# Routing stage of a mixture-of-experts layer: other PSUM banks, placing ahead in TensorE's slot, weights scaled on ScalarE

## The diff under test

The matmuls of `rank` write bank 3 in place of bank 7, and `place` has bank 7 to itself, so neither waits for the other any more. The logits of the late groups move from bank 3 to bank 4, which `turn` also uses; `turn` therefore waits for the logits of the group before. `place` stands first in TensorE's slot, ahead of `turn` and `fc1`. The scaling of `w2` moves from GpSimd (four operations in slots 9 to 12) to ScalarE (one operation for each expert and half, two experts a slot, from slot 8 on).

```diff
 @block.gpsimd
-                    def scale_w2(m):
-                        k, e0, e1 = m // 2, (0, EH)[m % 2], (EH, E)[m % 2]
-                        rows_k = w2[:, k, :].rearrange("p (e d) -> p e d", e=E)[:, e0:e1, :]
-                        pool.tensor_tensor(rows_k, rows_k, wmul[:, k, e0:e1].unsqueeze(2).to_broadcast([P, e1 - e0, D]),
-                                           ALU.mult).then_inc(w_scaled, 1)
...
-                        if 0 <= s - 9 < 4:
-                            pool.wait_ge(w2_loaded, 16 * (1 + W2N))
-                            scale_w2(s - 9)
 @block.tensor
                     def turn(n):
                         pe.wait_ge(xn2_made, n + 1)
                         wait(pe, xnT_made, n)
+                        wait(pe, logits_kept, n)
...
-                                last = pe.matmul(bank[:, 3, i * (E + 1):i * (E + 1) + E], xnT[:, k, i * P:(i + 1) * P],
+                                last = pe.matmul(bank[:, 4, i * (E + 1):i * (E + 1) + E], xnT[:, k, i * P:(i + 1) * P],
...
                     def rank(g):
                         pe.wait_ge(seen_made, GT * (g + 1))
                         wait(pe, rank_read, g)
-                        wait(pe, out_kept, g - 3)
-                        pe.matmul(bank[0:E, 7, 64 + g:65 + g], seen[g % 2][:, 0, :], ones[:, 0:1], start=True, stop=True)
+                        pe.matmul(bank[0:E, 3, 64 + g:65 + g], seen[g % 2][:, 0, :], ones[:, 0:1], start=True, stop=True)
...
                     def place(g, h):
                         if h == 0:
-                            wait(pe, rank_read, min(g + 3, GROUPS))
                             wait(pe, out_kept, g)
...
                     for s in range(SLOTS_ALL):
+                        if 0 <= s - 3 < GROUPS:
+                            place(s - 3, 0)
+                            place(s - 3, 1)
                         for n in late_at(s, 1):
                             turn(n)
                         for e in fc1_at(s):
                             fc1(e)
                         if s == GROUPS + 2:
                             spread_blocks()
-                        if 0 <= s - 3 < GROUPS:
-                            place(s - 3, 0)
-                            place(s - 3, 1)
 @block.scalar
+                    def scale_w2(e):
+                        if e == 0:
+                            act.wait_ge(w2_loaded, 16 * (1 + W2N))
+                        for k in range(KD):
+                            of_e = w2[:, k, e * D:(e + 1) * D]
+                            last = act.activation(of_e, of_e, ACT.Copy, scale=wmul[:, k, e:e + 1])
+                        last.then_inc(w_scaled, 1)
...
                         for n in late_at(s, 0):
                             normalise(n)
+                        for e in range(2 * (s - 8), min(E, 2 * (s - 7))):
+                            if s >= 8:
+                                scale_w2(e)
```

More of the change, by code:

```diff
@@ L1665, in rank @@
                         wait(pe, rank_read, g)
-                        wait(pe, out_kept, g - 3)
-                        pe.matmul(bank[0:E, 7, 64 + g:65 + g], seen[g % 2][:, 0, :], ones[:, 0:1], start=True, stop=True)
+                        pe.matmul(bank[0:E, 3, 64 + g:65 + g], seen[g % 2][:, 0, :], ones[:, 0:1], start=True, stop=True)
                         if g == GROUPS - 1:
-                            pe.matmul(bank[0:E, 7, 65 + g:66 + g], seen[0][:, 0, :], ones[:, 0:1], start=True, stop=True)
-                        pe.matmul(bank[:, 7, 0:GT * E], earlier, taken[g % 2].rearrange("p i e -> p (i e)"),
+                            pe.matmul(bank[0:E, 3, 65 + g:66 + g], seen[0][:, 0, :], ones[:, 0:1], start=True, stop=True)
+                        pe.matmul(bank[:, 3, 0:GT * E], earlier, taken[g % 2].rearrange("p i e -> p (i e)"),
                                   start=True, stop=False)
-                        pe.matmul(bank[:, 7, 0:GT * E], ones[:], seen[g % 2][:].rearrange("p i e -> p (i e)"),
+                        pe.matmul(bank[:, 3, 0:GT * E], ones[:], seen[g % 2][:].rearrange("p i e -> p (i e)"),
                                   start=False, stop=True).then_inc(ranked, 1)
@@ L1687, in spread_blocks @@
                         pe.wait_ge(blocks_made, 1)
-                        wait(pe, logits_kept, LATE)
+                        wait(pe, rank_read, GROUPS)
                         pe.matmul(bank[0:COLS, 3, FULL:FULL + 2 * GROUPS + 1], same_expert, blocks_at[:], start=True, stop=True)
@@ L1877, in keep_logits @@
                         dve.tensor_copy(all_logits[:, g * GT:(g + 1) * GT, 0:E],
-                                        bank[:, 3, 0:GT * (E + 1)].rearrange("p (i e) -> p i e", e=E + 1)[:, :, 0:E])\
+                                        bank[:, 4, 0:GT * (E + 1)].rearrange("p (i e) -> p i e", e=E + 1)[:, :, 0:E])\
                            .then_inc(logits_kept, 1)
@@ L1921, in rows @@
                         dve.tensor_tensor(one_row, chosen[s],
-                                          bank[:, 7, 0:GT * E].rearrange("p (i e) -> p i e", e=E).unsqueeze(2)
+                                          bank[:, 3, 0:GT * E].rearrange("p (i e) -> p i e", e=E).unsqueeze(2)
                                           .to_broadcast([P, GT, TOPK, E]), ALU.mult).then_inc(row_step, 1)
                         if g == GROUPS - 1:
-                            dve.tensor_copy(counts_at[:, GROUPS:GROUPS + 1], bank[0:E, 7, 65 + g:66 + g])
-                        dve.tensor_copy(counts_at[:, g:g + 1], bank[0:E, 7, 64 + g:65 + g]).then_inc(rank_read, 1)
+                            dve.tensor_copy(counts_at[:, GROUPS:GROUPS + 1], bank[0:E, 3, 65 + g:66 + g])
+                        dve.tensor_copy(counts_at[:, g:g + 1], bank[0:E, 3, 64 + g:65 + g]).then_inc(rank_read, 1)
                         dve.wait_ge(row_step, 5 * g + 1)
```

## The program it belongs to

```python
x = x + attn(layernorm(x))                       # selective scan over 1024 steps
xt = layernorm(x).reshape(-1, 256)               # 8192 tokens
scores = softmax(xt @ gate_w.T)                  # 15 experts
topk_w, topk_idx = top_k(scores, 3)              # weights normalised to sum 1
h, g = split(xt @ fc1_w[e].T + fc1_b[e])         # 256 + 256, for each expert e
yexp = (gelu(g) * h * geglu_mult[e]) @ fc2_w[e].T + fc2_b[e]
ys = (gelu(gs) * xs * s_geglu_mult) @ s_fc2_w.T + s_fc2_b   # shared expert, width 512
x = x + sum_of_three(topk_w * yexp) + ys
```

## Baseline

| | before |
|---|---|
| median of 3 runs | 1667.57 us (1659.38 to 1671.02) |
| profiled execution | 1667.67 us |
| its span in the trace | 1665.9 us |
| TensorE matmul busy | 1396.7 us (84%) |
| VectorE busy | 1117.4 us (67%) |
| ScalarE busy | 1021.9 us (61%) |
| GpSimd busy | 1043.1 us (63%) |
| moved by DMA | 297.34 MB, mean 178 GB/s |

### Its profile

The page is one execution under the profiler, slowest core; times in us unless marked ns, Lnnn a source line. Parts: engine busy times, 40 slices in busy tenths (PEclk is TensorE's granted clock), DMA queues, the critical chain, the costliest instruction groups (busy, mean ns, idle before and its releaser), DMA issues. The chain is left out here.

```text
span 1665.9 us, 25480 instructions
## 1 busy us (share of the span) xinstructions
PE 1396.7 (84%) x5868; PEld 900.6 (54%) x5868; DVE 1117.4 (67%) x2359; ACT 1021.9 (61%) x1908; POOL 1043.1 (63%) x925
## 2 busy tenths in 40 slices
PE   6883568888897889298689677999999999999995
PEld 3331445455464555166466664666666666666663
DVE  5663998898899898365746543446666666666665
ACT  6877878889899887268487662333333333333331
POOL 6886999999999998200300004666666666666662
PEclk9997559899999999599799888999999999999998
DMA  3754243764755543877668533244444444544554
GB/s 140 265 194 167 99 144 114 258 213 161 277 168 162 192 160 142 289 281 268 231 237 274 178 121 126 88 139 141 161 149 163 171 152 158 175 153 150 170 163 148
DMA packets 98877, 297.34 MB, mean 178 GB/s; under 512 B 18096, under 2 KB 19120, under 8 KB 98608
## 3 DMA queue, kind: packets, MB, share of 16 engines
q1 hardware_dynamic: 74512, 223.44, 38.8%
q0 software_dynamic: 19968, 54.55, 9.5%
q10 hardware_dynamic: 4256, 17.71, 2.9%
HBM read 183.98 MB, written 111.67 MB: 177 GB/s over the span
## 5 line engine op out<-in xcount | busy, mean ns | idle before, releaser
L2192 PE MATMUL bank<-arena_dt,xgT 128*128 x832 | 393.9, 596 | 0.1
L2157 POOL DMA_INDIRECT choice_out<-ye,ids x208 | 205.8, 989 | 163.4 <-DVE ye L2292 160.0
L844 DVE TENSOR_TENSOR_SCAN state<-bank,state 128x1024 f32<-128x1024 f32 x128 | 291.5, 2278 | 15.8 <-POOL state L735 14.5
L735 POOL TENSOR_TENSOR state<-arena_x,b_all 128x1024 f32<-128x1024 f32 x128 | 300.3, 2371 | 1.2 <-DVE arena_x L838 1.2
L2258 ACT ACTIVATE gluT<-bank 128x256 f32<-128x256 f32 x208 | 79.7, 383 | 321.8 <-PE bank L2201 321.8
L2278 DVE TENSOR_TENSOR hid<-bank,arena_x 128x512 f32<-128x512 f32 x208 | 143.8, 691 | 183.1 <-PE bank L2192 183.1
L785 PE MATMUL bank<-arena_x,arena_dt 128*128 128x512 f32 x416 | 211.9, 634 | 44.4 <-ACT arena_dt L627 23.3
L2148 POOL DMA_INDIRECT xg<-x_norm,tokens x208 | 202.3, 973 | 70.7 <-issue 60.9
L763 PE MATMUL bank<-ident,state 128*128 128x128 f32 x1024 | 172.2, 316 | 63.6 <-DVE y_acc L853 35.9
L763 PEld LDWEIGHTS bank<-ident,state 128*128 128x128 f32 x1024 | 153.4, 212 | 124.9 <-DVE state L844 61.8
L2209 PE MATMUL bank<-arena_x,gluT 128*128 x832 | 213.9, 380 | 0.0
(11 more groups left out here) (219 smaller groups left out, 2345.0 us busy)
## 6 DMA issues: line engine op xcount, KB each, us to landing
b_all<-bc_rows SPq DMA_DIRECT2D x64, 512.0 KB, 4.4
hid_rows<-arena_dt SPq DMA_DIRECT2D x52, 512.0 KB, 5.3
hidr<-hid_rows SPq DMA_DIRECT2D x48, 512.0 KB, 4.7
y_in<-choice_out SPq DMA_DIRECT2D x32, 768.0 KB, 4.9
xin_in<-in_x SPq DMA_DIRECT2D x16, 512.0 KB, 3.6
x_skip<-xin_in SPq DMA_DIRECT2D x16, 512.0 KB, 2.7
x_norm<-arena_x SPq DMA_DIRECT2D x16, 512.0 KB, 5.4
xm<-x_mid SPq DMA_DIRECT2D x16, 512.0 KB, 3.3
```

The source lines that it names most:

```text
L735: pool.tensor_tensor(state[j % STATES][:, :, here], gT4[:, :, b % KEEP, here], b_all[j % BUFS][:, here].unsqueeze(1).to_broadcast([P, KD, ...
L844: dve.tensor_tensor_scan(h, decay(k), h, 0.0, ALU.mult, ALU.add).then_inc(scanned, 1)
L2157: pool.indirect_dma_start(out=choice_out, out_offset=bass.IndirectOffsetOnAxis(ap=ids[:, j:j + 1], axis=0), in_=ye[c][:], in_offset=None). ...
L2192: last = pe.matmul(bank[:, 2 + s, :], xgT[s][:, k, :], w1[:, k, ds(e_no * (2 * F), 2 * F)], start=(k == 0), stop=(k == KD - 1))
```

## Forecast, written ahead of the run

The prediction took a ring of waits between ScalarE, VectorE and TensorE to bound the routing stage: TensorE could regain 35.7 plus about 10 us, ScalarE 62.5 less 15.5. About two thirds of 46, 31 us, gave 1636 us, between 1624 and 1651.

## Timing with the edit

Change in run time: -2.9%.

The changed kernel takes 1616.84 us (median of 4 runs, 1616.28 to 1619.62) against 1667.74 us before (4 runs, 1659.38 to 1671.02): a ratio of 0.9706, 95% interval 0.9668 to 0.9743, or 50.9 us less. The profiled execution took 1617.35 us, with a span of 1615.6 us.

The account below looks back on a forecast made before the run.

Parts of the forecast that it names:

- the two waits that it named: Routing stage, 690 to 950 us: ScalarE idles 62.5 us ahead of the one-hots, TensorE 35.7 us ahead of placing.
- Both bounds are near 46: Routing stage: TensorE can regain 35.7 plus about 10 us; ScalarE 62.5 less 15.5 us, which leaves 47.
- about two thirds, 31 us: Routing stage: the share of the bounds near 46 us taken as the gain, giving 1636 us.
- matmuls busy for a shorter time: TensorE in the routing stage: about 10 us more to regain, estimated from the clocks of full and waiting slots.
- TensorE's bound: Routing stage: TensorE can get back 35.7 us of waits and about 10 more, near 46 us.
- 15 held back: Routing stage: the part of the 46 us bound not counted as gain when 31 us was taken.
- the two reasons given: For taking only 31 us: new waits appear in the ring, and DMA share is already 0.86 in a full slot.
- The other bound, ScalarE's: Routing stage: ScalarE could regain 62.5 us but takes on 30 scalings at 15.5 us, which leaves 47.
- the tighter engine: Slots with the weight scaling: ScalarE was said to become the tighter engine there, with scalings of 15.5 us in all.
- 15.44 us of the idle time: One TensorE wait ahead of placing, after GpSimd's 13.62 us scaling of second weights; should go nearly whole.
- bring ScalarE's next one-hots forward: Routing slots: with ranks in their own bank, placing at the front and ScalarE's next one-hot come 4 to 6 us earlier.
- The prediction's way to a slower kernel: Scalings delay ScalarE's row copies and gelus, loads become late, all 46 us are eaten; time about 1675 us.

## Review

### Why the prediction was too high

It forecast 1636 us, between 1624 and 1651; the kernel took 1616.84 us. The direction and the two waits that it named were right, the size was not: 50.9 us in place of 31.

The main cause of the outcome is the bank that ranks and placed rows shared. Placing of one group could not start before VectorE had read the ranks of a later one; each slot went through VectorE, TensorE's placing and ScalarE's next one-hots in a row. With the ranks and late logits in other banks, the waits that go with this, and nothing else changed, the kernel took 1624.72 us against 1669.33 us, 44.6 us less. The prediction named this wait: it said that between 690 and 950 us TensorE idled 35.7 us ahead of placing for it, and ScalarE 62.5 us ahead of the one-hots. After the change TensorE's wait for the ranks is zero and ScalarE's is 2.0 us. On the reason for such a wait, the Trainium skill, "PSUM — Partial Sum Buffer", section "PSUM bank collisions raise a hardware error", says that engines must be kept apart by bank and group of 32 partitions, and not by address; ranks and rows lay in different columns of one bank. No run here shows a collision, since every kernel keeps the waits that its banks need.

The step that failed is the sum: "Both bounds are near 46. I take about two thirds, 31 us, since new waits appear in the ring and the DMA share is already 0.86 in a full slot". Its bound was too small. From the first `fc2` matmul of group 2 to that of group 14, twelve slots, the kernel takes 178.6 in place of 226.5 us, 47.9 us less, and TensorE's timeline says what they are made of:

| term, twelve slots | prediction, us | measured, us |
|---|---|---|
| waits for the read of the ranks that go | 35.7 | 41.1 |
| waits ahead of `turn` that go | nothing | 6.6 |
| matmuls busy for a shorter time | about 10 | 12.5 |
| sum: TensorE's bound | near 46 | 60.2 |
| waits that come, and the loads | 15 held back | 12.3 |
| net | 31 | 47.9 |

- The waits for the ranks were read up to 950 us; the last one, of 5.59 us, ends at 953.21.
- The waits of 3.11 and 3.47 us ahead of `turn`, for ScalarE's normalised tokens, were put at nothing. The changed kernel has neither.
- TensorE's granted clock in the twelve slots rose from 0.91 to 1.00, and its matmuls were busy 166.3 in place of 178.8 us. Over the whole stage the same 1194 matmuls were busy 9.6 us less; ahead of and behind the twelve slots they were busy 3.0 us longer (67.1 in place of 64.2 us).
- The 15 us that were held back were near what came: 12.3 us, of which 9.8 are ten waits of 0.98 us for the copy of the placed rows. Of the two reasons given, the waits came and the loads did not hold TensorE, at 300 GB/s and a DMA share of 0.84 in the twelve slots; ScalarE waited for its loads for 18.1 us (690 to 940 us) where it had waited 11.7.
- The other bound, ScalarE's, charged 15.5 us for 30 scalings and called it the tighter engine in their slots. The scalings measured 12.7 us, and a kernel that leaves them out took 1619.24 us, no less than with them: ScalarE then waited 31.2 in place of 18.1 us for its loads, while TensorE set the pace.

That the net gain lies so near to the bound of 46 us is therefore in part chance: the terms that the sum left out cover the waits that came.

The prediction put 15.44 us of the idle time down to GpSimd's scaling. For the kernel before, that was mostly right: with the scaling alone on ScalarE it took 1654.67 us, 14.0 us less, the wait in that slot was 3.69 us, and the stretched copies of 3.13 us became 0.17 us again. In the trace before, GpSimd's later three products start at 816.81, 819.95 and 823.70 us, and VectorE's held operations end at 816.88, 820.02 and 823.77, each 0.07 us later: a small operation gets through only when one product, of 3.1 to 3.8 us, gives way to the next. The Trainium skill, "SBUF — State Buffer", section "Who interferes with whom", says of VectorE's 2-port modes, which a copy can enter, that the pair of ports which the two engines share is locked for a whole instruction and that the other engine blocks fully; this trace agrees. But the gains do not add up to 44.6 plus 14.0. With the banks split, the same 13.62 us of hold are still there and cost less, because TensorE has other work in part of that time: putting the scaling back on GpSimd cost 7.7 us with placing at the front, and nothing that the runs tell apart with placing behind `fc1` (1624.72 against 1623.22 us, with runs from 1622.6 to 1626.3 and from 1620.8 to 1625.2).

The prediction also said that placing at the front would bring ScalarE's next one-hots forward. It does: with the banks split, ScalarE waited 14.9 us ahead of the one-hots with placing behind `fc1` and 2.0 us with it at the front. But only part of that wait showed in the time: placing put back behind `fc1` made the kernel only 6.4 us slower (1623.22 us), and the loss lies in the two slots where the turn then waits 3.92 us for ScalarE's tokens. With the ranks in the shared bank the front even hurt: 1700.99 us, slower than before.

The prediction's way to a slower kernel, with ScalarE's row copies late and the loads late, did not come: TensorE waited 6.7 us for ScalarE's row copies between 690 and 940 us, 5.6 us before.

Why the front and the engine of the scaling are worth 8 us only together is read from the slots, not tested apart: with the banks split, each alone left 1624.51 and 1623.22 us against 1624.72 with neither. In the kernel with neither, the hold and the second turn's wait fall into the same slot and hide each other: that slot takes 26.2 us, with the scaling on ScalarE alone added 21.6 us, with placing at the front alone added 24.3 us, and with both 15.9 us.

### What to carry to other kernels

When two products of different groups share one PSUM bank at different columns, look at what their mutual waits tie together: here the wait ran through three engines once a slot, and another bank alone gave 44.6 of 50.9 us. Where a removed wait leaves one engine full, make the sum on that engine, over the whole stage: every wait that goes (here 41.1 and 6.6 us), the time that its work takes less at the higher clock (12.5 us), and every wait that was hidden and will show (12.3 us). Don't charge another engine for work that fits into what it still waits for: without 12.7 us of scalings on ScalarE the kernel was no faster (1619.24 against 1616.84 us). Move an operation forward in an engine's order only after its inputs and its bank are free by then: the same move gained 6.4 us with a bank of its own (1623.22 to 1616.84) and cost 46.3 us with the shared one (1654.67 to 1700.99).

### What the runs showed of the hardware

- Large GpSimd products held VectorE's 12-column operations, which take 0.17 us, for 3.03 to 3.46 us each, in every kernel that kept them; what this cost depended on what else TensorE could do: 14.0 us in the kernel before, and with split banks 7.7 us with placing at the front and nothing clear of the runs' spread (1.5 us) with placing behind `fc1`.
- The wait alone is not always the whole price of a stall: behind most of the longer ones TensorE ran slower. In the kernel before, placing took 4.67 us after a wait of 15.44 us, in a window with a granted clock of 0.55 (814 to 832 us), and a slot with a wait of 3.7 us had 0.91; behind a wait of 2.95 us it took 2.88 us all the same. In the changed kernel placing takes 2.88 us and the slots are at 1.00.
- One core moved 300 GB/s over the twelve slots of the changed kernel, at a DMA share of 0.84, without its loads holding TensorE.
